# Moving six weight chunks from the first stage of a routed feed-forward kernel into its early tiles

## The diff under test

Twelve chunks instead of 18 stay in stage one, spaced two and three steps apart instead of one and two. The other 18 go beside the early slots, three in five slots instead of one in two. Their landing places alternate between six buffers (the still empty places of experts 7 and 6) instead of three. There are 25 early token tiles and 7 late ones, instead of 21 and 11; the number of slots stays 135.

```diff
-    S1T = 21
+    S1T = 25
@@
-        by_kind = [w[:, E - 1, :, :, :].rearrange("p k a d -> p (k a d)").bitcast(F32) for w in (wg, wu, wd)]
+        by_kind = [[w[:, e, :, :, :].rearrange("p k a d -> p (k a d)").bitcast(F32) for w in (wg, wu, wd)]
+                   for e in (E - 1, E - 2)]
@@
-        Q1 = 18
+        Q1 = 12
         FIRST = 8
@@
-        sum_step = {q: 5 * q // 3 for q in range(Q1)}
-        sum_slot = {q: FIRST + 2 * (q - Q1) for q in range(Q1, QN)}
+        sum_step = {q: 5 * q // 2 for q in range(Q1)}
+        sum_slot = {q: FIRST + 5 * (q - Q1) // 3 for q in range(Q1, QN)}
         sum_slot[QN - 2] += 2
         sum_slot[QN - 1] += 4
@@
             if q < QN - 3:
-                return by_kind[q % 3]
+                return by_kind[q // 3 % 2][q % 3]
             return stage_late if q == QN - 2 else stage
@@
+        def place(q):
+            at = landing(q)
+            return "late" if at is stage_late or at is by_kind[0][DOWN] else id(at)
+
         def same_place(q):
-            before = [p for p in range(q) if landing(p) is landing(q) or (landing(p) is stage_late and q % 3 == DOWN and
-                                                                          Q1 <= q < QN - 3)
-                      or (q == QN - 2 and Q1 <= p < QN - 3 and p % 3 == DOWN)]
-            return max(before, default=-1) + 1
+            return max((p for p in range(q) if place(p) == place(q)), default=-1) + 1
@@
-            pad_behind = {max(q - 2 if q < Q1 else same_place(q) - 1, 0): q for q in range(DOWN, QN, 3)}
+            pad_behind = {(max(q - 2, 0) if q < Q1 else same_place(q) - 1 if same_place(q) else q - 4): q for q in range(DOWN, QN, 3)}
```

## The computation

```python
def cond(x):                       # [16, 256, 512]
    H = x @ W.T
    delta = ((x @ A[adapter_idx].T) @ Bm[adapter_idx].T) * scalings[adapter_idx]
    return H + delta

def ffn(h):                        # 8 experts of width 352, shared width 704
    shared = silu(h @ Ws_gate) * (h @ Ws_up) @ Ws_down
    scores = softmax(h @ W_router)
    vals, idx = top_k(scores, 2)
    y = [silu(h @ We_gate[e]) * (h @ We_up[e]) @ We_down[e] for e in range(8)]
    return shared + sum(vals[k] * y[idx[k]] for k in range(2))

out = x + ffn(cond(x))             # all in float32
```

## The kernel as it stood

| | before |
|---|---|
| median of the runs | 1046.97 us (1045.97 to 1050.01) |
| profiled execution | 1045.22 us, span 1043.5 us |
| PE busy | 1010.4 us (97%) |
| DVE busy | 550.4 us (53%) |
| ACT busy | 545.0 us (52%) |
| POOL busy | 313.5 us (30%) |

### Profiler output for the unedited kernel

One profiled execution on the slowest core, in us unless ns is written; L12 is line 12 of the kernel. 1 busy time (PEld: TensorE's weight loads), 2 busy tenths in 40 slices (PEclk: granted clock), 3 DMA queues, 4 the chain that ended last, 5 costly groups with the idle time before them and its releaser, 6 DMA issues.

```text
span 1043.5 us, 22611 instructions
## 1 busy us (share of the span) xinstructions
PE 1010.4 (97%) x7483; PEld 624.7 (60%) x7484; DVE 550.4 (53%) x1447; ACT 545.0 (52%) x747; POOL 313.5 (30%) x422
## 2 busy tenths in 40 slices
PE   4999999899999999999999999999999999989997
PEld 3666666556556666666666666666666666645654
DVE  6888887377766665663333333333333333444453
ACT  3788876534555544445555555555555555422332
POOL 1011002001777300024444444444444544330000
PEclk9999999999999999999999999999999999999999
DMA  5567767523334532124444444444444444382111
GB/s 172 170 232 235 228 234 248 192 72 133 89 120 128 133 119 89 52 72 81 83 87 81 80 83 83 85 80 81 81 88 74 88 83 78 63 281 80 61 60 40
DMA packets 66953, 120.56 MB, mean 116 GB/s; under 512 B 13592, under 2 KB 23976, under 8 KB 66376
## 3 DMA queue, kind: packets, MB, share of 16 engines
q0 software_dynamic: 19216, 46.31, 22.5%
q1 hardware_dynamic: 47688, 73.57, 21.6%
HBM read 75.80 MB, written 52.71 MB: 123 GB/s over the span
## 4 chain that ended last, share of the span: by engine, by line
PE 74%; DVE 13%; DMA 8%; ACT 2%; SPq 1%; issue 1%; ACTq 0%; DVEq 0%
PE ps L1264 28%; PE ps L1316 23%; PE ps L1271 14%; DMA wu<-in_x_dram 5%; PE ps L1296 4%; PE ps L1152 3%; DVE wg L788 1%; PE ps L1145 1%; DVE small L749 1%; DVE h L794 1%; DVE wg L818 1%; DVE wu L818 1%; DMA ht_dram<-hturn 1%; DMA out_dram<-acc 1%; DVE wg L786 1%
## 5 line engine op out<-in xcount | busy, mean ns | idle before, releaser
L1264 PE MATMUL ps<-wg,ht 128*128 (+1 forms) x1080 | 325.3, 313 | 4.0 <-DMA ht<-ht_dram 3.9
L1264 PE MATMUL ps<-wu,ht 128*128 (+1 forms) x1080 | 325.0, 313 | 0.0
L1316 PE MATMUL ps<-wd,at 128*128 (+3 forms) x1215 | 286.5, 381 | 3.2 <-ACT at L720 3.2
L1085 DVE SCALAR_TENSOR_TENSOR act<-ps,cu,act 128x352 f32<-128x352 f32 x135 | 78.8, 584 | 361.8 <-ACT act L727 361.6
L731 ACT ACTIVATE a<-act,fsm 128x352 f16<-128x352 f32 x135 | 79.4, 588 | 236.1 <-DVE fsm L765 236.1
L1316 PEld LDWEIGHTS ps<-wd,at 128*128 128x128 f16 (+1 forms) x1215 | 117.7, 98 | 132.3 <-issue 9.6
L720 ACT ACTIVATE at<-ps 128x768 f16<-128x768 f16 x135 | 109.3, 810 | 131.3 <-PE ps L1296 131.3
L1271 PE MATMUL ps<-wg,ht 128*128 (+1 forms) x540 | 163.0, 312 | 0.0
L1271 PE MATMUL ps<-wu,ht 128*128 (+1 forms) x540 | 163.0, 313 | 0.0
L1264 PEld LDWEIGHTS ps<-wg,ht 128*128 128x128 f16 x1080 | 105.6, 98 | 61.3 <-DMA ht<-ht_dram 4.4
L1264 PEld LDWEIGHTS ps<-wu,ht 128*128 128x128 f16 x1080 | 105.9, 98 | 56.0
(11 more groups left out here) (193 smaller groups left out, 1073.0 us busy)
## 6 DMA issues: line engine op xcount, KB each, us to landing
wu<-in_x_dram SPq DMA_DIRECT2D x32, 256.0 KB, 4.5
h_dram<-h SPq DMA_DIRECT2D x32, 256.0 KB, 2.1
ht_dram<-hturn SPq DMA_DIRECT2D x32, 256.0 KB, 2.4
ht<-ht_dram SPq DMA_DIRECT2D x32, 256.0 KB, 3.1
acc<-in_x_dram SPq DMA_DIRECT2D x21, 256.0 KB, 2.7
sum_dram<-acc SPq DMA_DIRECT2D x21, 256.0 KB, 2.0
out_dram<-sum_dram POOLq DMA_DIRECT2D x21, 256.0 KB, 8.0
sum_dram<-in_x_dram POOLq DMA_DIRECT2D x12, 256.0 KB, 6.9
```

The costliest lines, as they stand in the source:

```text
L1085: V.scalar_tensor_tensor(out=act[:, :], in0=p_u[s.par], scalar=col(cu, s.n), in1=act[:, :], op0=ALU.mult, op1=ALU.mult).then_inc(s_a, 1)
L1264: pe.matmul(dst[s.par], ht[:, s.hpar, HI, k, :], weights(w, s, e, k, wh), start=(k == 0 and wh == HI), stop=False)
L1316: mm = pe.matmul(p_y[prev.par], at[0:rows, prev.par, a_, k, :], weights(wd, prev, e, k, b_)[0:rows], start=(m == 0), stop=(m == len(parts) ...
```

## Expected

The prediction took TensorE to set the pace nearly everywhere, with a second loop, of x, at the same pace in stage one. It summed -5 + 3 = -2 us to 1045 us, 8 times in 10 between 1036 and 1053 us.

## Timing with the edit

New time over old: 1.0239, so slower.

The changed kernel takes 1071.89 us (1071.22 to 1074.09) against 1046.7 us before: 1.0239 times the time before, 95% interval 1.0223 to 1.0255. It is 25 us slower, where 1045 us was forecast. (1046.7 us is the median of the four runs before; the 1046.97 us of the table ahead is one of them.) The profiled execution after is the slowest of its four, so the profiled pair differs by 28.9 us of span, and the medians by 25.2 us.

The account below looks back on a forecast made before the run.

Parts of the forecast that it names:

- six small matmuls: Early slots: six more small matmuls on TensorE, which has nothing spare there, were priced at 0.5 us lost.
- The adverse case: Stage one bound by TensorE alone gains nothing; 12 doubled slots cost a further 0.4 us each: about 1055 us.
- The doubled slots: Early slots: a sum and a high split share some 12 slots, delaying ScalarE's copy; 0.2 us each, 2.5 us lost.
- The gain in stage one: Stage one: fewer chunks ease the loop of x that holds TensorE back; 0.15 us for each of 32 steps, some 5 us gained.
- The final copy: End of the kernel: the longer final copy should still fit behind seven late tiles; no time was priced for it.

## Looking back

### Why the prediction was wrong

**The main cause.** The change made the time 25 us longer because its new spacing, three sums in five slots, puts sums beside odd slots, the second of a token tile's two. A chunk due there is loaded behind the store of a tile's sum and the next load of its rows in SyncE's one order, so it lands late; ScalarE waits in its order for the chunk, 20.9 us in seven waits, and TensorE for ScalarE's copy behind it, 21.1 us in seven waits. With only those loads issued one slot earlier the changed kernel took 1047.6 us instead of 1071.89; with only its sums shifted from even to odd slots the kernel before took 1071.77 us.

**The step that failed.** The prediction priced the chunks moved to the early slots by ScalarE's passes that meet in one slot (2.5 us) and by six small matmuls (0.5 us), 3 us in all, and gave their loads no price there. It had seen SyncE hold a load of x behind a chunk's load in stage one, and did not ask the same of the early slots: which issue stands ahead of each chunk's load, and what that issue waits for. One load left SyncE at 279.22 us, 0.7 us before ScalarE was ready for the chunk, and took 5.99 us to land; with the seven loads issued earlier the same one left at 262.34 us, and no sum waited. The six landing places were not what decided: none of SyncE's waits there is for a freed place. How much is due to the store's own wait for the sum, and how much to the wait for its landing (3.55 us for this one), was not tried apart.

**The adverse case.** The prediction named a way to a slower kernel: TensorE alone binds stage one, so that nothing is gained there, and ScalarE's two passes in one slot cost more than the estimate, together 1055 us. Stage one did gain little from the chunks, and a slot with two passes cost about twice the estimate, but together these are a few us and not the 25; the late loads were not among its reasons.

**The doubled slots.** Slots in which ScalarE makes both a sum and a high split were estimated at 0.2 us for each of 12, 2.5 us. By the tables of places there are ten. With the loads in time TensorE waited 0.40 to 0.44 us for the copy in just ten slots, 4.2 us in all; with all sums at even slots, two apart, these waits were gone and the kernel took 1043.4 us, 4.2 us less. The mechanism was right, the size about half.

**The gain in stage one.** Estimated at 5 us, 0.15 us for each of 32 steps, on the view that VectorE and the load of x hold TensorE back. That loop did go: the chain of waits there became TensorE alone. But the stretch that the estimate started from left TensorE idle for only 0.19 of 30 us, about 1 us over stage one, and between 30 and 160 us TensorE issued 1,228 matmuls instead of 1,219, which at that pace is 1 us in 130. The profiled execution began the early slots 3.0 us sooner, and with the loads in time, or all sums at even slots, 5.7 and 6.4 us; with 25 early tiles alone, and stage one's chunks untouched, it was 5.1 us already. So most of what was gained goes with the tiles and not with the chunks, and that the size came near 5 us is luck. These are single executions, and the one with 25 tiles alone was the fastest of ten that spread over 7.5 us. GpSimd's copy of x to the sums near the end of stage one has eight transfers instead of twelve with 25 tiles, but TensorE's wait there (2.7 us before, 2.4 us after) hardly changed in the profiled pair, though it was 0.3 us at most in the other three kernels with 25 tiles; the cause of this part stays open.

**The final copy.** GpSimd's copy of the early tiles' sums to the output was forecast to fit behind seven late tiles. It does end long before the kernel (the last of 25 transfers is issued at 997.5 us, and none takes over 14.1 us), but TensorE's one wait for `ht` at the head of the late slots grew from 3.9 to 6.8 us, most of the last stretch's 3.3 us. Here too SyncE's order counts: this load of `ht` stands behind the first late tile's store, which took 10.11 us to land (9.38 us before), and then took 5.23 us itself (3.06 us before). The wait is about as long (7.1 us) with 25 early tiles alone.

**What held.** Moving six more chunks beside the early slots is nearly free there if the loads come in time and no slot has two passes: 0.9 us in the early slots with all sums at even slots. The median of 1043.4 us lies close to the forecast of 1045 us, but that kernel is not the one that was forecast.

### What to carry to other kernels

When a table of places moves work to another parity, follow its load to the queue that issues it and read what stands ahead in that queue, and what that waits for; a free buffer does not make a load early. A check is cheap: for each load, compare the issue in the trace with the first moment at which its buffer was free. An engine whose busy share is half can still stop the one that is full, if it waits in its order for a load ahead of the copy that the full one needs.

### What the runs showed of the hardware

A wait cost more than its length. After 5.11 us of waiting for ScalarE's copy TensorE's next nine matmuls ran at a granted clock of 0.57 (between 287 and 291 us) and took 3.80 us against 1.97 us one slot later, so that this one stall cost 1.8 us more than the idle time that the waits show. Behind two other waits of this kind, of 3.54 and 7.09 us, the nine took 3.49 us each. ScalarE did nothing past the instruction that waited: its copy followed the late sum at 286.61 us, though TensorE had written what it copies by 281.2 us. The Trainium skill says in "TensorE: Matmul & The Clock Gate", section "Architectural detail: the array is 16× 32×32, not 1× 128×128", that ScalarE's queue is a strict first-in, first-out one; the trace agrees, with the 5.30 us in which ScalarE ran nothing before that sum.
